# Relative attention: two key tiles to a round of TensorE tilings

**Profile.** How to read it: one execution, slowest core, us unless ns; L and a number is a source line. 1 busy time by engine, 2 the same in 40 slices (tenths; PEclk the granted TensorE clock), 3 DMA queues, 4 the chain that set the end, 5 groups by cost and what they waited for, 6 DMA issues and landing times.

```text
span 2205.5 us, 43024 instructions
## 1 busy us (share of the span) xinstructions
PE 2056.8 (93%) x13792; PEld 1159.8 (53%) x13792; DVE 1411.5 (64%) x1857; ACT 1197.0 (54%) x2297; POOL 508.3 (23%) x493
## 2 busy tenths in 40 slices
PE   5999999699986999999589999999999999985998
PEld 2344443477763344443335555555555555554887
DVE  6999996556658899995654444444444444425777
ACT  2788888266641788888214444444444444442554
POOL 2000000078861000000121222222112222002664
PEclk8899999599996899999759999999999999997999
DMA  8444442121105444442431111112111111113654
GB/s 275 123 115 115 122 108 74 48 107 59 48 0 174 109 127 108 122 116 62 140 90 46 45 45 44 44 52 59 44 44 44 44 44 45 28 31 125 218 217 145
DMA packets 90287, 198.95 MB, mean 90 GB/s; under 512 B 19888, under 2 KB 49328, under 8 KB 84784
## 3 DMA queue, kind: packets, MB, share of 16 engines
q1 hardware_dynamic: 90224, 198.15, 31.7%
HBM read 163.47 MB, written 36.18 MB: 91 GB/s over the span
## 4 chain that ended last, share of the span: by engine, by line
PE 47%; DVE 2%; DMA 1%; issue 1%; SPq 1%; ACT 0%; DVEq 0%; ACTq 0%
PE PS L729 16%; PE PS L714 8%; PE PS L804 8%; PE PS L739 7%; PE PS L723 5%; PE PS L697 2%; PE PS L706 0%; DMA Ks<-in_kv 0%; PE PS L525 0%; SPq L361 0%; PE PS L747 0%; DMA Ws_r<-w_stack 0%; PE PS L555 0%; DVE st L945 0%; DVE xn L957 0%
## 5 line engine op out<-in xcount | busy, mean ns | idle before, releaser
L1138 DVE TENSOR_REDUCE M<-PS 128x1 f32<-128x1024 f32 x512 | 598.8, 1220 | 54.7 <-PE PS L608 54.6
L1406 ACT ACTIVATE PR<-PS 128x512 f32<-128x512 f32 x1024 | 535.5, 589 | 109.7 <-PE PS L628 108.8
L1159 DVE TENSOR_REDUCE M<-PS 128x1 f32<-128x1024 f32 x256 | 313.4, 1224 | 422.1 <-PE PS L714 422.1
L1444 ACT ACTIVATE PR<-PS 128x512 f32<-128x512 f32 x512 | 305.7, 597 | 458.6 <-PE PS L729 452.0
L628 PE MATMUL PS<-Qs_r,Ks_r 32*128 32x512 f32 x1024 | 379.6, 506 | 1.3 <-ACT PR L1406 0.9
L638 PE MATMUL PS<-PR,Va 128*32 128x256 f32 x4096 | 321.7, 399 | 0.0
L608 PE MATMUL PS<-Ks_r,Qs_r 32*128 32x512 f32 x1024 | 266.1, 515 | 16.6 <-DVE M L1138 11.0
L628 PEld LDWEIGHTS PS<-Qs_r,Ks_r 32*128 32x128 f32 x1024 | 152.6, 185 | 93.3 <-ACT PR L1406 69.0
L608 PEld LDWEIGHTS PS<-Ks_r,Qs_r 32*128 32x128 f32 x1024 | 98.7, 189 | 194.8 <-issue 126.2
L1576 POOL TENSOR_TENSOR Va<-Vt,nil 128x64 f32<-128x64 f32 x96 | 27.8, 293 | 728.0 <-PE PS L638 595.9
L1644 POOL TENSOR_TENSOR qk<-rt 128x512 f32<-128x512 f32 x64 | 82.0, 1281 | 358.1 <-DVE rt L1154 358.1
(11 more groups left out here) (187 smaller groups left out, 3032.0 us busy)
## 6 DMA issues: line engine op xcount, KB each, us to landing
Qs_r<-q_stack SPq DMA_DIRECT2D x384, 128.0 KB, 2.6
Ks_r<-k_stack SPq DMA_DIRECT2D x384, 128.0 KB, 3.1
Qs<-g_dram SPq DMA_DIRECT2D x30, 1024.0 KB, 4.8
o_dram<-Ob SPq DMA_DIRECT2D x96, 128.0 KB, 2.6
Ks<-g_dram SPq DMA_DIRECT2D x10, 1024.0 KB, 5.2
q_stack<-hl SPq DMA_DIRECT2D x18, 256.0 KB, 3.4
k_stack<-hl SPq DMA_DIRECT2D x18, 256.0 KB, 3.9
q_stack<-PR_r SPq DMA_DIRECT2D x18, 256.0 KB, 3.3
```

Source lines behind the costliest of these rows:

```text
L1138: e.tensor_reduce(M[:, s, qt:qt + 1], PS[:, 2 + 2 * (qt % 2):4 + 2 * (qt % 2), :] .rearrange("p a b -> p (a b)"), AX.X, ALU.max, negate=Tr ...
L1159: e.tensor_reduce(M[:, s, qt:qt + 1], PS[:, bk:bk + 2, :].rearrange("p a b -> p (a b)"), AX.X, ALU.max, negate=True).then_inc(max_done, 1)
L1406: e.activation(PR[:, kt % 4, qh * GW:(qh + 1) * GW], bank(RING[(x if x < 4 else x + 1) % 3]), ACT.Exp, scale=SCALE).then_inc(exp_done, 1)
L1444: e.activation(PR[:, kt % 4, qh * GW:(qh + 1) * GW], bank(TURN[kt % 2][qh]), ACT.Exp)\
```

**Starting point.**

| | before |
|---|---|
| median of 3 runs (lowest to highest) | 2205.27 us (2199.68 to 2215.58) |
| the profiled execution: its own time, its span | 2207.54 us, 2205.5 us |
| TensorE busy over the span | 2056.8 us, 93% |
| stretch 1300 to 1400 us: TensorE, VectorE, ScalarE, GpSimd busy | 99.63, 46.91, 43.52, 20.14 us |
| granted TensorE clock in that stretch, mean | 1.00 |
| one position in the loop (chain of waits: the same matmuls start at 1226.17 and at 1252.01 us) | 25.84 us |
| GpSimd's copy of the table E (128x1024), ahead of the attention, at 1060.07 us | 1.89 us |

**Computes.**

```python
p = (pe @ wp).reshape(2 * Ss - 1, H, HD)          # pe: sin and cos of the distance
ac = jnp.einsum('bihd,bjhd->bhij', q, k)
bd_full = jnp.einsum('bihd,phd->bhip', q, p)
bd = bd_full[:, :, jnp.arange(Ss)[:, None], rel]   # row i takes distance i - j
att = jax.nn.softmax((ac + bd) * scale, axis=-1)
attn_out = jnp.einsum('bhij,bjhd->bihd', att, v).reshape(Bs, Ss, Ds) @ wo
```

**Change tried.** A round now takes two key tiles: the 32-row matmuls of both tiles come first, then the 128-row matmuls of both, then the values of the pair of tiles before. The 32-row angle product `prep` moves from the row tile 0 to row tile 2, beside `stack_turned` of the second tile, and its last one moves to the next position. The second tile's maxima scores no longer use two 32-row and two 128-row matmuls but four of 128 rows (`scores4`): the stacked queries and keys hold four copies each, so their product is four times the wanted one, and E4 is four times the table E; the maxima of those rows are scaled by 0.25. The turned maxima no longer use bank 7 but lie beside the values in bank 6. GpSimd makes E4 by two additions over the table.

```diff
-        Ws, Ws_r = two("Ws", [KR, SLOTS, 2 * P])
+        Ws, Ws_r = two("Ws", [P, SLOTS, 2 * P])
+        WROW = slice(2 * KR, 3 * KR)
...
+        E4 = XT_r[:, 0:L]
...
-                    if p == 0 and not (isinstance(n, int) and n < 3):
-                        e.wait_ge(mt_copied, HB + n - 1)
                     e.wait_ge(prep_mul, 4 * n + p)
-                    e.matmul(bank(7), Ws_r[:, s, (p % 2) * P:(p % 2 + 1) * P],
-                             Qs_r[0:KR, s, (p // 2) * GW:(p // 2 + 1) * GW], start=True, stop=True)\
+                    e.matmul(bank(7), Ws_r[WROW, s, (p % 2) * P:(p % 2 + 1) * P],
+                             Qs_r[WROW, s, (p // 2) * GW:(p // 2 + 1) * GW], start=True, stop=True)\
                         .then_inc(prep_ps, 1)
...
+                def scores4(n, s, qt, bk, before):
+
+                    e.wait_ge(max_done, 2 + 8 * (HB + n) + qt - before)
+                    if qt % 4 == 0:
+                        e.wait_ge(prep_split, 2 * n + qt // 4 + 1)
+                    for q, k, first in ((Qs_r[:, s, :], Ks_r[:, s, :], True), (Ahs[s], E4, False)):
+                        for kh in range(2):
+                            m = e.matmul(bank(bk + kh), q[:, qt * P:(qt + 1) * P], k[:, kh * GW:(kh + 1) * GW],
+                                         start=first, stop=not first)
                     m.then_inc(s_done, 1)
...
-                def values(n, s, kt):
+                def values(n, s, kt, rows_next=True):
...
+                    if kt == 2:
+                        e.wait_ge(mt_copied, HB + n + 1 + rows_next)
...
-                def max_row(n, s, preps):
+                def max_row(n, s, alone=False):
 
                     e.wait_ge(max_done, 2 + 8 * (HB + n) + 8)
-                    e.wait_ge(prep_mul, preps)
-                    e.matmul(PS[0:QT, 7, 0:P], M[:, s, :], ident[:], start=True, stop=True).then_inc(mt_done, 1)
+                    e.matmul(PS[0:QT, 6, 256:256 + P], M[:, s, :], ident[:], start=alone, stop=True,
+                             skip_group_check=True).then_inc(mt_done, 1)
...
-                    for kt in range(QT):
+                    for c in range(QT // 2):
+                        kt = 2 * c
                         stack_turned(n, s, kt)
                         if ahead:
                             stack_scores(n + 2, s2, kt)
-                        if prepare and 2 <= kt < 6:
-                            prep(n + 3, s3, kt - 2, block + (s >= 1))
+                        stack_turned(n, s, kt + 1)
+                        if c == 0 and ahead and not first:
+                            prep(n + 2, s2, 3, block + (s >= 2))
+                        if c > 0 and prepare:
+                            prep(n + 3, s3, c - 1, block + (s >= 1))
                         if ahead:
                             scores(n + 2, s2, kt)
-                        turned(n, s, kt)
-                        if kt == 0:
-                            if not first:
-                                values(n - 1, (s - 1) % SLOTS, QT - 1)
-                        else:
-                            values(n, s, kt - 1)
-                        if kt == 1 and rows_next:
-                            max_row(n + 1, (s + 1) % SLOTS, 4 * (n + 3) if prepare else 4 * NH)
+                        turned(n, s, kt, 0)
+                        turned(n, s, kt, 1)
+                        turned(n, s, kt + 1, 0)
+                        if ahead:
+                            scores4(n + 2, s2, kt + 1, 2, 0)
+                        turned(n, s, kt + 1, 1)
+                        for k in range(kt - 2, kt):
+                            if k >= 0:
+                                values(n, s, k, rows_next)
+                            elif not first:
+                                values(n - 1, (s - 1) % SLOTS, QT + k)
+                        if c == 1 and rows_next:
+                            max_row(n + 1, (s + 1) % SLOTS)
...
-                            stack_scores(n, n, qt, FIRST[(QT * n + qt) % 3])
-                            scores(n, n, qt, FIRST[(QT * n + qt) % 3])
+                            scores4(n, n, qt, FIRST[(QT * n + qt) % 3], 2)
...
 # VectorE, in a position
-                    for kt in range(QT):
+                    for c in range(QT // 2):
+                        if c == 0 and ahead and not first:
+                            prep(n + 2, (s + 2) % SLOTS, 3)
+                        if c > 0 and prepare:
+                            prep(n + 3, (s + 3) % SLOTS, c - 1)
                         if ahead:
-                            row_max(n + 2, (s + 2) % SLOTS, kt)
-                        if prepare and 2 <= kt < 6:
-                            prep(n + 3, (s + 3) % SLOTS, kt - 2)
+                            row_max(n + 2, (s + 2) % SLOTS, 2 * c)
+                            row_max(n + 2, (s + 2) % SLOTS, 2 * c + 1)
...
 # ScalarE
-                    e.activation(MT[:, s, :], PS[0:QT, 7, 0:P], ACT.Copy).then_inc(mt_copied, 1)
+                    scale = 0.25 if isinstance(n, int) and n < 2 else cols[0:QT, 8:9]
+                    e.activation(MT[:, s, :], PS[0:QT, 6, 256:256 + P], ACT.Identity, scale=scale).then_inc(mt_copied, 1)
...
-                        if kt == 0 and not first:
+                        if kt == 1 and not first:
                             evacuate(n - 1, (s - 1) % SLOTS, pairs)
-                        if kt == 1 and rows_next:
+                        if kt == 3 and rows_next:
                             max_copy(n + 1, (s + 1) % SLOTS)
-                        if prepare and kt in (4, 6):
-                            high(n + 3, (s + 3) % SLOTS, kt // 2 - 2)
+                        if kt == 2 and ahead and not first:
+                            high(n + 2, (s + 2) % SLOTS, 1)
+                        if kt == 5 and prepare:
+                            high(n + 3, (s + 3) % SLOTS, 0)
...
 # GpSimd, once, before the attention
                     own(copy(Eh[:], PR[:, 3, :]))
                     own.settle()
+                    own(e.tensor_tensor(E4, Eh[:].bitcast(F32), Eh[:].bitcast(F32), ALU.add))
+                    own.settle()
+                    own(e.tensor_tensor(E4, E4.bitcast(F32), E4.bitcast(F32), ALU.add))
+                    own.settle()
```

More of the change, by code:

```diff
@@ L118, in two_layers @@
         SRC = sb("SRC", [P, TT, P])
-        XT = sb("XT", [P, TT * P])
+        XT, XT_r = two("XT", [P, TT * P])
         ident = sb("ident", [P, P])
@@ L124, in two_layers @@
         rel = sb("rel", [P, 2, L])
-        cols = sb("cols", [P, 8])
+        cols = sb("cols", [P, 9])
         rows = sb("rows", [P, 3, P])
@@ L365, in load_rel @@
                 load_qk(n, s)
-                e.dma_start(Ws_r[:, s, :].bitcast(F32), w_stack[bass.ds(n, 1)].rearrange("n r t -> (n r) t")).then_inc(ws_in[s], 16)
+                e.dma_start(Ws_r[WROW, s, :].bitcast(F32), w_stack[bass.ds(n, 1)].rearrange("n r t -> (n r) t")).then_inc(ws_in[s], 16)
             def attention(a):
@@ L693, in prep, with stack_scores, scores @@
                         e.wait_ge(ws_in[s], 16 * (block + 1))
-                    if p == 0 and not (isinstance(n, int) and n < 3):
-                        e.wait_ge(mt_copied, HB + n - 1)
                     e.wait_ge(prep_mul, 4 * n + p)
-                    e.matmul(bank(7), Ws_r[:, s, (p % 2) * P:(p % 2 + 1) * P],
-                             Qs_r[0:KR, s, (p // 2) * GW:(p // 2 + 1) * GW], start=True, stop=True)\
+                    e.matmul(bank(7), Ws_r[WROW, s, (p % 2) * P:(p % 2 + 1) * P],
+                             Qs_r[WROW, s, (p // 2) * GW:(p // 2 + 1) * GW], start=True, stop=True)\
                         .then_inc(prep_ps, 1)
-                def stack_scores(n, s, qt, bk=2):
-                    e.wait_ge(max_done, 2 + 8 * (HB + n) + qt - (2 if isinstance(n, int) and n < 2 else 0))
+                def stack_scores(n, s, qt):
+                    e.wait_ge(max_done, 2 + 8 * (HB + n) + qt)
                     for kh in range(2):
                         rows_ = slice((2 + kh) * KR, (3 + kh) * KR)
-                        e.matmul(bank(bk + kh), Qs_r[rows_, s, qt * P:(qt + 1) * P],
+                        e.matmul(bank(2 + kh), Qs_r[rows_, s, qt * P:(qt + 1) * P],
                                  Ks_r[rows_, s, kh * GW:(kh + 1) * GW], start=True, stop=False)
-                def scores(n, s, qt, bk=2):
+                def scores(n, s, qt):
                     if qt % 4 == 0:
@@ L713, in scores @@
                     for kh in range(2):
-                        m = e.matmul(bank(bk + kh), Ahs[s][:, qt * P:(qt + 1) * P], Eh[:, kh * GW:(kh + 1) * GW],
+                        m = e.matmul(bank(2 + kh), Ahs[s][:, qt * P:(qt + 1) * P], Eh[:, kh * GW:(kh + 1) * GW],
                                      start=False, stop=True)
+                    m.then_inc(s_done, 1)
+                def scores4(n, s, qt, bk, before):
[6 more added lines that the diff above has]
```

(39 more changed lines are left out.)

**Estimate beforehand.** TensorE, busy 99.63 of 100 us, was taken to bound the kernel. Positions of 24.2 instead of 25.84 us save 48 us over 30, the last two some 4, GpSimd may add 4: 2158 us, range 2138 to 2186.

**Outcome.** Run time went down by 2.5%.

| | before | after |
|---|---|---|
| median (lowest to highest), 4 runs each | 2205.12 us (2199.68 to 2215.58) | 2151.73 us (2146.87 to 2157.63) |
| the profiled execution: its own time, its span | 2207.54, 2205.5 us | 2154.38, 2152.2 us |
| one position of the loop (chain of waits) | 25.84 us | 24.26 us |
| first 32-row matmul of position 0 to the first matmul behind the attention | 817.92 us | 766.54 us |
| last angle product ahead of the first scores to position 0 | 37.85 us | 28.96 us |

The ratio of the times is 0.9753, with a 95% interval from 0.9726 to 0.9779: 53 us less. The prediction said 2158 us, from 2138 to 2186.

The account below looks back on a forecast made before the run.

Parts of the forecast that it names:

- 24.2 us per position: Attention loop: four paired rounds of 6.00 us and about 0.2 for the maxima row, against 25.84 us before.
- 48 for the first 30: Attention loop: 1.6 us less per position on 30 positions, 48 us in all.
- some 4 for the last two: Last two positions, which have no scores: some 4 us more gained.
- two whole-array matmuls more per pair: Paired round: 0.46 us more at full width, paid by one pass through the tilings and by the angle product.
- the thinnest place: Next round's scores come some 2 us after scores4's end begins; the 1.22 us row maximum leaves about 0.3 us.
- The wait of 0.5 us per round: Maximum's or last exponential's wait not covered: 120 rounds, 60 us, giving 2215 us; chance of slower 0.04.
- GpSimd's two additions over the table: Front of the kernel: the additions may add 4 us, by the 1.89 us of GpSimd's copy each.

**Why the prediction was right.**

**The main cause.** TensorE set the pace, and it now goes through its three tilings (32-row tiles, whole array, 32-column tiles) once for two key tiles instead of once for each. With this alone undone, and every matmul kept, a pair takes 6.55 us instead of 6.02, and the kernel takes 2221 us instead of 2152: 0.9% more than before the change. So the saved passes are worth 67 us over the 32 positions, more than the whole gain of 53 us, and they pay for the added matmuls. The Trainium skill, "TensorEngine Tiling (Array Packing)", section "Key Properties", states that a change of tiling mode drains the engine; the 0.53 us per pass are in line with that.

**The account of a position.** The prediction added up the distances between matmul starts to 24.2 us per position (four pairs of key tiles), from 25.84; it is 24.26. By runs that undo one part each, pairing saves 4 x 0.53 = 2.12 us; the angle product beside the second tile's 32-row matmuls 4 x 0.22 = 0.88 (with it put back into a row tile that is in use, the round took 6.24 us and the kernel 2175.6); and the maxima row in another bank, so that no angle product waits for its copy, 0.29 once per position (with it put back, that round took 6.31 us). Against this stand two whole-array matmuls more in each pair, 4 x 0.46 = 1.84 by the distance of 0.23 from start to start. That leaves 1.45 of the 1.58 us that were measured; 0.13 us are not assigned. The 32 positions together became 51.4 us shorter, where the prediction had 48 for the first 30 and some 4 for the last two; measured are 47.0 and 4.4.

**The price of scores4.** The prediction charged two whole-array matmuls more per pair, 0.46 us, for staying in one tiling, and the four take 0.93 us where it had 0.92. It is the cheaper way here: with the old form of these scores put back in the middle of the round, the round took 6.20 us instead of 6.02, and the kernel 2168.0.

**The new waits.** At the thinnest place, a row maximum that must end before the next scores go into its banks, the prediction had about 0.3 us to spare; in the round shown after the change it is 0.38 us. The wait of 0.5 us per round that the prediction feared didn't come. (Its 60 us on top of 2158 make 2218 us, not the 2215 stated.)

**Two terms outside the loop were wrong, both to the same side.** The prediction had nothing for the scores of the first two heads ahead of position 0. That stretch became 8.9 us shorter, for the most part because the granted clock rose there from 0.50 to full; with the old scores put back there alone, it stayed at 0.50, the stretch took 39.5 us instead of 29.0, and the kernel took 2164.8 us. Position 0 then began at the low clock too, and the 32 positions took 2.17 us longer, so some 2.2 of their 51.4 us come from the clock as well. Not all of the 8.9 us need be the clock's: while it was still at 0.50 the new scores started 1.71 us apart (1118.96 to 1120.67), the old ones 1.87 (1112.62 to 1114.49), which over 16 scores makes 2.6 us, an estimate; no run separates the two. And the prediction charged 4 us for GpSimd's two additions over the table. GpSimd's timeline before the change:

```profile
1060.07 1.89 POOL L1576 TENSOR_TENSOR Eh<-PR,nil 128x1024 fp32r<-128x1024 f32 x1 [51.94 <-DMA PR<-in_rel]
...
1064.34 1.26 POOL L1585 TENSOR_TENSOR X<-X,SRC 128x512 f32<-128x512 f32 x1
...
1090.44 1.26 POOL L1585 TENSOR_TENSOR X<-X,SRC 128x512 f32<-128x512 f32 x1 [8.85 <-DVE SRC L957]
```

And after it:

```profile
1065.60 1.89 POOL L1601 TENSOR_TENSOR Eh<-PR,nil 128x1024 fp32r<-128x1024 f32 x1 [51.10 <-DMA PR<-in_rel]
1067.57 1.89 POOL L1621 TENSOR_TENSOR XT_r<-Eh 128x1024 fp32r<-128x1024 f32 x1
1069.54 1.89 POOL L1623 TENSOR_TENSOR XT_r<-XT_r 128x1024 fp32r<-128x1024 f32 x1
...
1073.83 1.26 POOL L1610 TENSOR_TENSOR X<-X,SRC 128x512 f32<-128x512 f32 x1
...
1096.03 1.26 POOL L1610 TENSOR_TENSOR X<-X,SRC 128x512 f32<-128x512 f32 x1 [8.85 <-DVE SRC L976]
```

The first residual sum comes 8.23 us after the table's copy instead of 4.27, but the last one 30.43 instead of 30.37: the groups behind the first wait for VectorE, and the 4 us are gone by then. With 51.4 us from the 32 positions, 8.9 from the stretch ahead of them and nothing lost on the table, the kernel would have come to 2145 us (an estimate, 2205 less 60.3), 13 below the prediction. That it came to within 6.3 us of 2158 is partly luck. In the two profiled executions the first angle product started 4.65 us later after the change (1106.13 against 1101.48), the way from there to the last angle product ahead of the scores took 0.98 us more, and what follows the attention 1.34 us more. The table's copy, ahead of the two additions, started anywhere from 1055.44 to 1065.60 us in the six profiled kernels with this front, so the later start isn't shown to come from the change. A reading of the granted clock ahead of the loop, 0.50 in the kernel before, would have shown that there was something to win.

**What to carry to other kernels.**

Where TensorE is busy all the time and changes its tiling in each round, a round over more work saves the whole pass, here 0.53 us per pair of tiles, and this can outweigh matmuls that are made wider so as not to leave the tiling (here 0.46 us per pair). Price such a change by the distances from start to start in the timeline, each change of tiling by itself, then look for the reads that must be over in the new order. Read the stretches ahead of the loop as well, above all their granted clock.

**What was not expected of the hardware.**

The granted clock didn't go with the busy time that the profile gives. Ahead of the first position, with the old scores put back there (32-row and 128-row matmuls by turns), TensorE was busy 8.00 of 8.00 us and stayed at 0.50, as it did when busy 7.26 of 7.30 us before the change. In the changed kernel, with 128-row matmuls one behind the other there, it was busy 4.00 of 4.00 us at 0.50, was at 0.98 in the 4 us that followed, and stayed at full through a stretch in which it was busy 5.85 of 8.00 us. The Trainium skill, "TensorE: Matmul & The Clock Gate", section "What's actually happening", says that the clock is set by how busy the engine has recently been; if the profile's busy time is taken for that, the 8.00 busy us at 0.50 don't bear it out. What in those matmuls makes the difference was not tried.

A 32-row matmul in an idle row tile started 0.01 us behind its neighbours in other tiles; behind one in its own tile it started 0.24 us later, and the round took 0.22 us longer.
